# Attention scores issued only in pairs, and the maxima and masks of two short heads in one matmul each

## The chip, the cores and the metric

One core of a Trainium2 chip. The metric is the device time of one execution in microseconds; the kernel before was run three times. All times below come from those runs or from one profiled execution.

## The reference, cut to what matters

A transformer block over x of shape (4, 1024, 128): layer norm with adaptive scale and shift, causal attention with 16 heads of 8 dimensions and rotary positions, then a router over 8 experts and their feed-forward layers. The change touches the attention alone:

```python
scores = jnp.einsum('bnqh,bnkh->bnqk', q, k) / scale
scores = jnp.where(causal, scores, jnp.finfo(scores.dtype).min)
attn = jax.nn.softmax(scores, axis=-1)
ctx = jnp.einsum('bnqk,bnkh->bnqh', attn, v)
```

## The kernel before, in words

**Units.** Attention is done in 16 units of four heads each (4 batches, 4 groups of heads). q and k of a unit lie in SBUF with the four heads on 32 partitions each: heads 0 and 1 on partitions 0 to 63, heads 2 and 3 on 64 to 127. k is kept twice (`k_s[k][:, j, :]`), with only the even or only the odd heads set and zeros elsewhere, so that a matmul over one half (64 rows, `PAIR`) gives the product of one head. Two matmuls on different halves can be in the array together. q and k are split in high and low parts, and two more rows of q carry the negated row maximum, so the score matmul gives scores less their maximum.

**Two passes.** First the row maxima of unit v are found: for a block of 128 queries, score matmuls (L984) write two PSUM banks, on the diagonal a mask is added by a matmul of the identity with a bf16 mask (L989), and VectorE reduces the two banks at once (L756). This is a piece; a unit has 20 of them (`max_pieces`, L86). Where two heads fit in a bank (width 128 or 256, four pieces per unit) a piece covers four heads, otherwise two. Then VectorE splits the maxima, PE turns them (`turn_neg`, L993), and SyncE writes them into the rows of q. Second, the scores of the unit are computed again with keys as rows (`score`, L1024), ScalarE takes the exponential into `probs` (L572), GpSimd zeroes the upper part on the diagonal (L453), and PE multiplies with the values (`weigh_values`, L1006 and L1018, which also sums the rows). At the end of each half of the queries ScalarE copies the context (L580), PE turns it (`turn_context`, L999) and VectorE divides by the sums (L784, L786).

**Steps.** A unit has 12 steps (`KEYS`): 4 blocks of keys for the first 512 queries, 8 for the second 512. In a step of over 256 queries each head's scores are an item of their own, in the order of heads 0, 2, 1, 3 (halves 0, 1, 0, 1); in a narrower step an item has two heads. There are 40 items in a unit.

**What sets the order.** PE's order is written out by hand in L1061 to L1069. A step has four slots j; in slot j PE issues item j of the step, then in slot 1 the weighting of the step two before, and then the pieces, turns and transposes planned for that slot (`fill_banks`). The plan (`vector_banks`, L109) spreads the pieces of the next unit over the 48 slots of this one by estimated costs; each fill takes one of two pairs of PSUM banks in turn, so a fill waits until VectorE has read the fill before the last (`bank_of`, L969). The transposes of the context stand at a slot given by `CTX_AT` (L83). The score items go around three banks (`SCORE_RING`): item n waits until the exp of item n - 3 is done (L1038). On the 2-head items both banks are taken at once, and the wait is for the newer one.

**The two helpers that are edited.** `max_piece` loops over the heads of a bank and over the two banks: for two heads it issues four matmuls of width w and, on the diagonal, four masks of 128 columns. `score` returns at once for the second call of a packed step, and otherwise issues one matmul per call, or four for a packed item.

Of the kernel before, what the change touches and what calls it, by code (L numbers as in the profile page):

```python
# [26 lines left out]
P = 128  # L27
# [6 lines left out]
CB = CH // P  # L34
G = 4
# [3 lines left out]
PAIR = 2 * HR  # L39
# [12 lines left out]
SCORE_RING = 3  # L52
# [17 lines left out]
def score_items():  # L70

    out, begin = [], []
    for q, (_, _, off) in enumerate(KEYS):
        begin.append(len(out))
        out += [(q, hs) for hs in (((0, 1), (2, 3)) if 2 * (CH - off) <= CH else ((0,), (2,), (1,), (3,)))]
    return out, begin + [len(out)]


ITEMS, FIRST_ITEM = score_items()
NI = len(ITEMS)  # L80
SLOTS = G * NQ
VALUES_SLOT = 1
CTX_AT = [(CB * G + 1), SLOTS + 1]  # L83


def max_pieces():  # L86
# [22 lines left out]
def vector_banks():  # L109
# [9 lines left out]
    def fill(slot, kind, unit, which):  # L119
        place[kind, unit, which] = len(place)  # L120
        fills.setdefault(slot, []).append((kind, unit, which))
# [16 lines left out]
    for s in range(SLOTS * UNITS):  # L138
# [7 lines left out]
        for c in range(2):  # L146
            if s >= CTX_AT[c] and (s - CTX_AT[c]) % SLOTS == 0:
                fill(s, CTX, (s - CTX_AT[c]) // SLOTS, c)
    fill(SLOTS * UNITS, CTX, UNITS - 1, 1)
# [7 lines left out]
def build(nc, x, w_in5, cols_in, bv, wo, wgT, w1T, w3T, w2T, cT, wmod,  # L157
# [6 lines left out]
    with ExitStack() as ctx:  # L164
        def sb(name, shape, dt=F32, where=ctx):
            return where.enter_context(nc.sbuf_tensor(name, shape, dt))

        def sem(name):
            return ctx.enter_context(nc.semaphore(name))

        ps = ctx.enter_context(nc.psum_tensor("ps", [P, 8, CH], F32))
# [4 lines left out]
        identb = sb("identb", [P, P], BF16)  # L176
        maskb = sb("maskb", [P, P], BF16)
# [36 lines left out]
        q_s = [r1[f"q{k}"] for k in range(BUFS)]  # L214
# [18 lines left out]
        k_s = [r1[f"k{k}"] for k in range(BUFS)]  # L233
# [24 lines left out]
        S = {n: sem(n) for n in names}  # L258
# [669 lines left out]
        def _(pe):  # L928
            mm, tp = nc.tensor.matmul, nc.tensor.transpose
            pe.wait_ge(S["silu_c_done"], 1)  # L930
            for slot in range(6):
                last = mm(ps[:, 7, slot * B:(slot + 1) * B], wmod_sb[:, slot * D:(slot + 1) * D], silu_c[:],
                          start=True, stop=True)
# [35 lines left out]
            def bank_of(place):  # L969
                if place >= 2:  # L970
                    pe.wait_ge(S["emptied"], place - 1)
                return B_MAX + 2 * (place % 2)

            def max_piece(v, m):

                banks, qb, c0, w, part = PIECES[m]
                k = v % BUFS
                if m == 0:
                    pe.wait_ge(qk_loaded[k], 16 * UNIT_DMAS * (v // BUFS + 1))
                bank = bank_of(PLACE[PIECE, v, m])  # L980
                for i in range(len(banks[0])):
                    for n in range(2):
                        rows, j = slice(PAIR * n, PAIR * (n + 1)), banks[n][i] % 2
                        last = mm(ps[:, bank + n, i * w:(i + 1) * w], q_s[k][rows, qb * P:(qb + 1) * P],  # L984
                                  k_s[k][rows, j, c0:c0 + w], start=True, stop=True)
                if part:
                    for n in range(2):
                        for i in range(len(banks[0])):
                            last = mm(ps[:, bank + n, (i + 1) * w - P:(i + 1) * w], identb[:], maskb[:], start=False, stop=True,  # L989
                                      skip_group_check=True)  # L990
                last.then_inc(S["filled"], 1)

            def turn_neg(v, c):  # L993
# [30 lines left out]
            def score(u, q, j):  # L1024

                c, kb, off = KEYS[q]
                k, w, n = u % BUFS, CH - off, FIRST_ITEM[q] + j
                if n >= FIRST_ITEM[q + 1]:
                    return
                if kb == j == 0:  # L1030
                    pe.wait_ge(neg_loaded[c], 16 * NEG_DMAS * (u + 1))
                packed = len(ITEMS[n][1]) == 2
                if packed and j == 1:
                    return
                at = NI * u + n
                newest = at + int(packed)
                if newest >= SCORE_RING:
                    pe.wait_ge(S["score_banks_free"], newest + 1 - SCORE_RING)  # L1038
                for i in range(1 + packed):
                    for bank in range(1 + packed):  # L1040
                        h = ITEMS[n + bank][1][i]
                        rows = slice(PAIR * (h // 2), PAIR * (h // 2 + 1))
                        last = mm(ps[:, (at + bank) % SCORE_RING, i * w:(i + 1) * w],  # L1043
                                  k_s[k][rows, h % 2, kb * P:(kb + 1) * P],
                                  q_s[k][rows, c * CH + off:(c + 1) * CH], start=True, stop=True)
                        if i == int(packed):
                            last.then_inc(S["scores_ready"], 1)

            def fill_banks(slot):
                for kind, u, which in FILLS.get(slot, ()):  # L1050
                    if kind == PIECE:
                        max_piece(u, which)
                    elif kind == NEG:
                        turn_neg(u, which)
                    else:
                        turn_context(u, which)
# [4 lines left out]
            for g in range(NQ * UNITS + 2):  # L1061
                for j in range(G):
                    if g < NQ * UNITS:
                        score(*divmod(g, NQ), j)
                    if g >= 2:
                        if j == VALUES_SLOT:
                            weigh_values(*divmod(g - 2, NQ))
                        fill_banks(G * (g - 2) + j)
# [100 lines left out]
            for half in range(2):  # L1169
                last = tp(ps[:, 5, half * P:(half + 1) * P],  # L1170
                          expert_w[:, half * 2 * NB:(half + 1) * 2 * NB, :].rearrange("p n e -> p (n e)"), identf[:])
# [56 lines left out]
```

## Time and profile before

| | |
|---|---|
| median of 3 runs | 1001.53 us (1001.0 to 1001.67) |
| the profiled execution | 1001.44 us |
| its span, first to last instruction | 999.4 us |
| mean granted clock of TensorE | 0.941 |
| PE busy | 868.7 us (87%) |
| VectorE (DVE) busy | 703.6 us (70%) |
| ScalarE (ACT) busy | 526.3 us (53%) |
| GpSimd (POOL) busy | 369.7 us (37%) |

The attention stage runs from about 110 us to 620 us, the experts follow. How to read the rows: PE is the matmul side of TensorE and PEld its weight loads, which can lie beside matmuls; "x2" is the number of instructions merged in a line; a number such as L1043 is the line of the kernel that issued it. In the timeline the first number is the start in us from the span's beginning and the second the time to the end of the last of the merged instructions, so starts of following lines can lie before the end of the one ahead. The end of a matmul is modelled. A bracket names idle time ahead of the line and what ended it.

### The profile page before, as it was taken

The numbers are of one execution on the slowest core, as the hardware profiler recorded it, in microseconds if no ns is written. First come the engines' busy times: TensorE is split into PE (matmuls) and PEld (weight loads), VectorE is DVE, ScalarE is ACT, GpSimd is POOL, SyncE is SP. The second block draws the span as 40 slices with busy tenths as digits, with TensorE's granted clock in tenths as the row PEclk, the third lists the DMA queues.
The fourth block names the chain that finished last, engine by engine and source line by source line (L and its number), as shares of the span: only waits on it lengthen the run. The fifth ranks groups of instructions, "written<-read, shape, count | busy, mean of one in ns | idle before, by whom it ended". The sixth has DMA issues, their size and how long they took to land. (4 is left out here: it accounts for less than half of the span.)

```text
span 999.4 us, 15448 instructions
## 1 busy us (share of the span) xinstructions
PE 868.7 (87%) x5278; PEld 501.4 (50%) x5278; DVE 703.6 (70%) x1136; ACT 526.3 (53%) x1002; POOL 369.7 (37%) x382
## 2 busy tenths in 40 slices
PE   4777899999999999999999998664699999999997
PEld 2433444444334343444344343444587778778775
DVE  3868677777777777777777770587577777777775
ACT  3211366666666666566665667323355555555553
POOL 3673111121111211121112112564366666667664
PEclk9986699999999999999999999765799999999998
DMA  6585401110011101110111000000522212221210
GB/s 188 151 256 165 157 7 33 35 35 24 13 35 35 35 2 35 35 35 2 35 35 35 3 2 1 1 0 0 111 63 67 70 52 82 65 70 66 64 42 11
DMA packets 33256, 53.81 MB, mean 54 GB/s; under 512 B 4784, under 2 KB 14768, under 8 KB 32688
## 3 DMA queue, kind: packets, MB, share of 16 engines
q1 hardware_dynamic: 31312, 50.48, 18.0%
q10 hardware_dynamic: 1888, 2.60, 0.8%
q8 instruction: 34, 0.56, 0.2%
q14 instruction: 22, 0.18, 0.1%
HBM read 37.20 MB, written 15.34 MB: 53 GB/s over the span
## 5 line engine op out<-in xcount | busy, mean ns | idle before, releaser
L756 DVE TENSOR_REDUCE neg<-ps 128x2 f32<-128x1024 f32 (+2 forms) x320 | 349.9, 1117 | 118.9 <-PE ps L989 76.2
L572 ACT ACTIVATE probs<-ps 128x512 f32<-128x512 f32 (+2 forms) x640 | 315.2, 559 | 212.1 <-PE ps L1043 209.9
L453 POOL TENSOR_SCALAR_AFFINE_SELECT probs<-probs 128x512 f32<-128x512 f32 x128 | 81.6, 638 | 450.5 <-ACT probs L572 450.5
L514 POOL TENSOR_TENSOR gw_f<-g_f,wb 128x512 f32<-128x512 f32 x128 | 187.7, 1482 | 105.3 <-DVE g_f L888 91.8
L1043 PE MATMUL ps<-q,k 64*128 64x512 f32 (+3 forms) x768 | 189.3, 414 | 19.5 <-ACT probs L572 19.5
L984 PE MATMUL ps<-k,q 64*128 64x512 f32 (+3 forms) x768 | 165.6, 414 | 25.1 <-DVE neg L756 23.4
L1018 PE MATMUL ps<-probs,v_unit 128*32 128x512 f32 (+3 forms) x1536 | 166.0, 504 | 1.7 <-POOL probs L453 0.2
L893 DVE TENSOR_TENSOR g_lo<-gw_f,g_hi 128x512 fp32r<-128x512 f32 x128 | 117.2, 915 | 58.2 <-ACT g_hi L639 57.8
L1043 PEld LDWEIGHTS ps<-q,k 64*128 64x128 f32 x768 | 86.3, 187 | 104.4 <-ACT probs L572 76.3
L984 PEld LDWEIGHTS ps<-k,q 64*128 64x128 f32 x768 | 76.5, 194 | 101.5 <-DVE neg L756 58.7
L639 ACT ACTIVATE g_hi<-gw_f 128x512 fp32r<-128x512 f32 x128 | 80.9, 632 | 78.4 <-POOL gw_f L514 71.5
L635 ACT ACTIVATE s_f<-ps 128x512 f32<-128x512 f32 x128 | 75.9, 593 | 61.9 <-PE ps L1134 61.9
L888 DVE TENSOR_TENSOR g_f<-ps,s_f 128x512 f32<-128x512 f32 x128 | 87.5, 684 | 23.8 <-ACT s_f L635 22.5
L1132 PE MATMUL ps<-h_hi,w_hi 128*128 (+1 forms) x256 | 101.4, 396 | 1.7 <-DVE g_f L888 1.2
L1133 PE MATMUL ps<-h_lo,w_hi 128*128 (+1 forms) x256 | 101.0, 394 | 0.0
L1134 PE MATMUL ps<-h_hi,w_lo 128*128 (+1 forms) x256 | 100.9, 394 | 0.0
L989 PE MATMUL ps<-maskb,identb 128*128 128x128 bf16 x512 | 64.5, 231 | 0.0
L1143 PE MATMUL ps<-g_hi,w_hi 128*128 128x512 f32 x128 | 51.5, 403 | 8.6 <-DVE g_lo L893 8.5
L1132 PEld LDWEIGHTS ps<-h_hi,w_hi 128*128 128x128 f32 x256 | 49.0, 191 | 12.3 <-DVE g_f L888 1.4
L1133 PEld LDWEIGHTS ps<-h_lo,w_hi 128*128 128x128 f32 x256 | 49.0, 191 | 10.4
L1134 PEld LDWEIGHTS ps<-h_hi,w_lo 128*128 128x128 f32 x256 | 48.9, 191 | 10.4
L1018 PEld LDWEIGHTS ps<-probs,v_unit 128*32 128x32 f32 x1536 | 30.9, 108 | 42.4 <-issue 30.6
(109 smaller groups left out, 763.5 us busy)
## 6 DMA issues: line engine op xcount, KB each, us to landing
wb<-expert_w SPq DMA_DIRECT2D x64, 256.0 KB, 3.3
q<-q_split SPq DMA_DIRECT2D x64, 104.0 KB
k<-k_split SPq DMA_DIRECT2D x64, 96.0 KB
q_split<-qk_hi SPq DMA_DIRECT2D x16, 256.0 KB, 3.1
k_split<-qk_hi SPq DMA_DIRECT2D x16, 256.0 KB, 3.4
x_sb<-in_x SPq DMA_DIRECT2D x4, 512.0 KB, 4.8
q_split<-qk_lo SPq DMA_DIRECT2D x8, 256.0 KB, 3.3
k_split<-qk_lo SPq DMA_DIRECT2D x8, 256.0 KB, 3.5
```

The source lines that it names most:

```text
L453: nc.gpsimd.affine_select(out=tile, in_=tile, compare_op=ALU.is_ge, fill=0.0, base=0, pattern=[[0, G], [1, P]], channel_multiplier=-1).the ...
L514: nc.gpsimd.tensor_tensor(gw_f[:, f % AHEAD, :], g_f[:, f % AHEAD, :], wb[:, f // 2, :], ALU.mult).then_inc(S["gw_done"], 1)
L572: nc.scalar.activation(probs[:, q % BUFS, heads[0]:heads[-1] + 1, off:], ps[:, at % SCORE_RING, 0:len(heads) * (CH - off)].rearrange("p (h ...
L756: nc.vector.tensor_reduce(dst, src, axis=X, op=ALU.max, negate=True).then_inc(S["emptied"], 1)
L888: nc.vector.tensor_tensor(g_f[:, f % AHEAD, :], ps[:, 2 * (f % 2) + 1, :], s_f[:, f % AHEAD, :], ALU.mult).then_inc(S["g_done"], 1)
L893: nc.vector.tensor_tensor(g_lo[:, f % AHEAD, :], gw_f[:, f % AHEAD, :], g_hi[:, f % AHEAD, :].bitcast(F32), ALU.subtract).then_inc(S["glo_ ...
L984: last = mm(ps[:, bank + n, i * w:(i + 1) * w], q_s[k][rows, qb * P:(qb + 1) * P], k_s[k][rows, j, c0:c0 + w], start=True, stop=True)
L1018: last = mm(ps[32 * h:32 * h + 32, B_CTX, off:], v_unit[:, u % BUFS, kb, h, :], probs[:, q % BUFS, h, off:], start=kb == 0, stop=kb == CB ...
L1043: last = mm(ps[:, (at + bank) % SCORE_RING, i * w:(i + 1) * w], k_s[k][rows, h % 2, kb * P:(kb + 1) * P], q_s[k][rows, c * CH + off:(c + 1 ...
L1132: mm(bank, hi[:, fs], h2_hi[:, tok], start=True, stop=False)
L1133: mm(bank, hi[:, fs], h2_lo[:, tok], start=False, stop=False)
L1134: last = mm(bank, lo[:, fs], h2_hi[:, tok], start=False, stop=True)
```

## The change

- In `max_piece` the loop over the heads of a bank is gone. One matmul per half writes the scores of all heads of the bank (one or two), taking the even and the odd copy of k as one moving operand of `heads * w` columns. The mask is one matmul per bank, with the mask repeated for each head and written to the last 128 columns of each head.
- In `score` only even slots issue. A step of single-head items issues items 0 and 1 in slot 0 and items 2 and 3 in slot 2, one on each half of the array, after a wait that both banks are free. Packed steps issue what they did, in slot 0.
- `CTX_AT` moves the turn of the context by one slot, from slot 1 to slot 2 of its step, for both halves of the queries. The turn of the first 512 queries' context is planned in step 6's slots (`CTX_AT[0]`), where pairs are issued; it now stands behind the pair of slot 2 and any piece of that slot.

```diff
-CTX_AT = [(CB * G + 1), SLOTS + 1]
+CTX_AT = [CB * G + 2, SLOTS + 2]
...
-                for i in range(len(banks[0])):
-                    for n in range(2):
-                        rows, j = slice(PAIR * n, PAIR * (n + 1)), banks[n][i] % 2
-                        last = mm(ps[:, bank + n, i * w:(i + 1) * w], q_s[k][rows, qb * P:(qb + 1) * P],
-                                  k_s[k][rows, j, c0:c0 + w], start=True, stop=True)
+                heads, first = len(banks[0]), banks[0][0]
+
+                def rows(n):
+                    return slice(PAIR * n, PAIR * (n + 1))
+
+                for n in range(2):
+                    last = mm(ps[:, bank + n, 0:heads * w], q_s[k][rows(n), qb * P:(qb + 1) * P],
+                              k_s[k][rows(n), first:first + heads, c0:c0 + w], start=True, stop=True)
                 if part:
                     for n in range(2):
-                        for i in range(len(banks[0])):
-                            last = mm(ps[:, bank + n, (i + 1) * w - P:(i + 1) * w], identb[:], maskb[:], start=False, stop=True,
-                                      skip_group_check=True)
+                        dst = ps[:, bank + n, 0:heads * w].rearrange("p (h w) -> p h w", h=heads)
+                        last = mm(dst[:, :, w - P:], identb[:], maskb[:].unsqueeze(1).broadcast_to([P, heads, P]),
+                                  start=False, stop=True, skip_group_check=True)
...
-                if n >= FIRST_ITEM[q + 1]:
+                if j % 2 or n >= FIRST_ITEM[q + 1]:
                     return
                 if kb == j == 0:
                     pe.wait_ge(neg_loaded[c], 16 * NEG_DMAS * (u + 1))
-                packed = len(ITEMS[n][1]) == 2
-                if packed and j == 1:
-                    return
                 at = NI * u + n
-                newest = at + int(packed)
-                if newest >= SCORE_RING:
-                    pe.wait_ge(S["score_banks_free"], newest + 1 - SCORE_RING)
-                for i in range(1 + packed):
-                    for bank in range(1 + packed):
+                if at + 1 >= SCORE_RING:
+                    pe.wait_ge(S["score_banks_free"], at + 2 - SCORE_RING)
+                heads = len(ITEMS[n][1])
+                for i in range(heads):
+                    for bank in range(2):
...
-                        if i == int(packed):
+                        if i == heads - 1:
                             last.then_inc(S["scores_ready"], 1)
```

## Rows read from the trace of the kernel before

**Rows 1.** The page, busy time of each engine, its share of the span and instructions

```profile
PE 868.7 (87%) x5278; PEld 501.4 (50%) x5278; DVE 703.6 (70%) x1136; ACT 526.3 (53%) x1002; POOL 369.7 (37%) x382
```

**Rows 2.** Waits, 150 to 550 us: in all (us), times, longest (us)

```profile
ACT probs L572 <- PE ps L1043: 148.1, 171, 3.2
...
PEld ps L1043 <- ACT probs L572: 52.6, 84, 0.8
PEld ps L984 <- DVE neg L756: 39.3, 50, 1.1
```

**Rows 3.** Timeline, PE: start, us, operation, instructions merged; from W3 to W5

```profile
319.40 0.43 PE L1018 MATMUL ps<-probs,v_unit 128*32 128x128 f32 x8
319.76 0.50 PE L1043 MATMUL ps<-q,k 64*128 64x512 f32 x1
319.76 0.72 PE L984 MATMUL ps<-k,q 64*128 64x512 f32 x2
320.15 0.99 PE L1043 MATMUL ps<-q,k 64*128 64x512 f32 x2
320.65 0.72 PE L984 MATMUL ps<-k,q 64*128 64x512 f32 x2
321.13 0.49 PE L1043 MATMUL ps<-q,k 64*128 64x512 f32 x1
321.71 1.06 PE L1018 MATMUL ps<-probs,v_unit 128*32 128x512 f32 x8
322.71 0.66 PE L1003 MATMUL ps<-identf,cat 128*128 128x128 f32 x4
323.30 0.50 PE L1043 MATMUL ps<-q,k 64*128 64x512 f32 x1
323.30 0.67 PE L984 MATMUL ps<-k,q 64*128 64x384 f32 x2
323.90 0.28 PE L989 MATMUL ps<-maskb,identb 128*128 128x128 bf16 x2
324.11 0.50 PE L1043 MATMUL ps<-q,k 64*128 64x512 f32 x2
324.45 0.34 PE L984 MATMUL ps<-k,q 64*128 64x384 f32 x2
324.72 0.28 PE L989 MATMUL ps<-maskb,identb 128*128 128x128 bf16 x2
324.93 0.49 PE L1043 MATMUL ps<-q,k 64*128 64x512 f32 x1
325.36 1.06 PE L1018 MATMUL ps<-probs,v_unit 128*32 128x512 f32 x8
```

**Rows 4.** Timeline, ACT, the same stretch

```profile
319.50 1.58 ACT L572 ACTIVATE probs<-ps 128x512 f32<-128x512 f32 x3 [1.27 <-PE ps L1043]
320.95 0.62 ACT L580 ACTIVATE cat<-ps 128x512 f32<-128x512 f32 x1
...
323.83 0.60 ACT L572 ACTIVATE probs<-ps 128x512 f32<-128x512 f32 x1 [0.79 <-PE ps L1043]
```

**Rows 5.** Timeline, PE: short pieces in two places, and a piece of width 384

```profile
302.96 0.39 PE L984 MATMUL ps<-k,q 64*128 64x128 f32 x4
303.28 0.40 PE L989 MATMUL ps<-maskb,identb 128*128 128x128 bf16 x4
...
313.31 0.44 PE L984 MATMUL ps<-k,q 64*128 64x128 f32 x4
313.68 0.40 PE L989 MATMUL ps<-maskb,identb 128*128 128x128 bf16 x4
...
338.53 0.44 PE L984 MATMUL ps<-k,q 64*128 64x384 f32 x2
338.90 0.29 PE L989 MATMUL ps<-maskb,identb 128*128 128x128 bf16 x2
```

**Rows 6.** Timeline, DVE: a reduction of width 384

```profile
324.22 0.96 DVE L756 TENSOR_REDUCE neg<-ps 128x2 f32<-128x768 f32 x1 [0.24 <-PE ps L989]
```

## The prediction, made before the change was built

> **What bounds the kernel now.** I read the page's engine totals first, then the list of who waited for whom in the steady part of the attention stage, and then the instructions in order of time. The totals say only that TensorE (PE) is busy for most of the span [rows 1]; its ends are modelled, so that is no proof that it is the limit. The waits [rows 2] show a ring. In 400 us ScalarE waits 148.1 us for score matmuls, and PE's weight loads wait 52.6 us for ScalarE to free a score bank and 39.3 us for VectorE to free a maximum bank. No engine is saturated. What counts is PE's order, written out by hand, and what each entry in it waits for. So I price the change from the starts of successive entries, not from the engines' busy time.
>
> The order repeats in every unit (16 of them); I number the steps of a unit 0 to 11 and write W3 for weigh_values of step 3. One repeat is W3 to W5 [rows 3]. The reader should see three things there. A piece of two 64-row matmuls starts both halves together when the halves are free, as the singles of L1043 do at 324.11. A piece that is put between two singles keeps the singles apart: at 319.76 one L1043, two L984, then L1043 again at 320.15, and the same from 320.65 to 321.13. And 320.15 is no time chosen by PE: ScalarE's first exp of that run starts at 319.50 [rows 4], lasts 0.60, ends at 320.10, and PE goes on 0.05 later.
>
> **Short maxima and masks.** Four of the 20 pieces of a unit hold two heads per bank; each loses two of four matmuls and two of four masks. The columns stay the same.
> - Width 128, after a weighting or transposes: matmuls 313.31 to 313.68, 0.37 us [rows 5]. The new pair has 256 columns. A pair of 384 takes 0.37 (338.53 to 338.90), a column 0.42 ns at the granted clock by the pair of masks below, so 128 fewer give 0.32: 0.05 saved.
> - Width 128 right behind scores: 302.96 to 303.28, 0.32 us [rows 5]. A pair of 384 in that position takes 0.27 (324.45 to 324.72) [rows 3], one of 256 then 0.22: 0.10 saved.
> - Width 256: a pair of 512 is 0.05 above one of 384, 0.42, against the same two weight loads hidden behind 256 columns each. I take 0.01 for each of the two such pieces.
> - Masks: four last 0.40 [rows 5], two 0.28 [rows 3]: 0.12 for two more of 128 columns, 0.06 each, almost all of it columns (256 columns at 0.42 ns are 0.107, and I take that rate from this difference). Two masks of 256 columns stream as much, so I take nothing. The ends are 0.12 saved per piece (a wide mask as cheap as a narrow one) and 0.12 lost (the broadcast read or split write at half rate for the added columns); over 64 pieces that is 7.7 us either way. The nearest rows are the masks themselves, whose time goes with columns, hence the middle.
> Sum: 0.17 us per unit. It moves the start of everything behind it, so it passes on unless PE waits for VectorE anyway.
>
> Here the Trainium skill, TensorEngine Tiling (Array Packing), section Instruction Overhead, says more: each matmul carries an overhead of about 60 cycles. If that came on top of the columns, the 16 matmuls dropped per unit would give 16 x 25 ns = 0.4 us by its figure, an estimate, 6.4 us in all. The masks above speak against it, at 0.06 us for 128 columns. Nothing else in the sum rests on this.
>
> **Scores only in pairs.** Where no piece stands between the two singles they already run as a pair, so nothing changes except the wait. The old single waits for the exp three items back; now the first of a pair waits for the exp two items back as well, and what stands behind it on PE waits too. PE is rid of a lone single's slot where a piece stood between the two: one each in W3 to W4 and W4 to W5, one near W8.
>
> W3 to W4, before 319.40 to 321.71 = 2.31 us [rows 3]. New: the pair needs the first exp's end, so both singles start at 320.15 where the first used to start at 319.76. Score to exp is 0.53 (323.30 to 323.83) [rows 3, 4], so the next exp starts at 320.68 and ends at 321.28, and the next pair starts at 321.33. Then the piece, 0.34 behind (324.11 to 324.45) at 321.67, and warm before a weighting 0.32 (the 0.27 of 384 columns plus 0.05): W4 at 321.99. W4 also needs the context copy; it starts 0.49 after that exp (three exps last 1.58, so (1.58 - 0.60)/2) at 321.17, lasts 0.62, and W4 may follow 0.14 later as before (320.95 + 0.62 = 321.57, then 321.71), 321.93. PE is later. **+0.28 us.**
>
> W4 to W5, before 321.71 to 325.36 = 3.65 us. New, counted from W4: weighting 1.00; pair 0.34; piece of 384 with its mask 0.27 + 0.21, to 1.82; now the context transposes, which the change moved behind this pair and this piece, 0.59 (322.71 to 323.30), to 2.41; pair 0.34, to 2.75. The next masked piece needs the bank of the last one, two fills back: its mask starts at 1.61 and ends 0.28 later, the reduction starts 0.04 after and takes 0.96 [rows 6], so the bank is free at 2.89 and PE goes on at 2.94. Cold piece 0.37 and mask 0.21: W5 at 3.52. **-0.13 us**; the lone slot that goes was worth 0.43 (324.93 to 325.36), and the new wait and the colder start of that piece eat most of it. The move of the transposes costs nothing itself: they held PE for 0.59 where they stood before, and their reader on VectorE is behind them, with the next context a unit away.
>
> Around W8 the lone single at the end is followed by scores that wait for the same exp before and after, so I take nothing; both ends are 0 and the 0.33 of one slot. The other steps have fills that don't split pairs, or a weighting of about 1 us which covers the longer wait: nothing. What hides it is that weighting; without that cover a pair costs 0.05 + 0.53 + 0.60 = 1.18 us from start to start against 2 x 0.49 = 0.98, 0.20 more. There is no such cover in the first two steps of unit 0 (no weighting yet) and little in the last unit behind the narrow weightings (no pieces left): about five pairs, +1.0 us. Ends 0 and 2 us.
>
> Sum: per unit 0.28 - 0.13 - 0.17 = -0.02; over 15 like units -0.3; ends +1.0: **+0.7 us**. The profiled execution took 1001.44 us (span 999.4), the median of the runs is 1001.53, so I forecast 1002.1 us. A measurement of this kernel can tell about 0.2%, 2 us, from no change, so this is no change.
>
> **Rivals.**
> 1. Slower: PE blocked by the ring of three score banks. Place: the pair behind W3 and the one after it, which start 0.39 and 0.68 later than now. Point from which it decides: the later pieces feed VectorE late, and the piece behind the next pair finds its bank busy, so W4 to W5 gives nothing back and the 0.17 of the short pieces is swallowed by the wait before the piece that follows the turned negatives. For it: PE already waits 39.3 us for VectorE [rows 2]. Against: that wait is counted from a piece three steps earlier. Price 0.28 x 16 + 1.0 = 5.5 us: 1006.9; with only the 0.17 lost, 1004.8. Chance 0.24.
> 2. Faster: the removed lone slot in W4 to W5 comes through whole, 0.43, because the bank is free in time. 0.28 - 0.43 - 0.17 = -0.32 per unit, times 15, plus 1.0: -3.8, 997.6. For it: five slots really become four. Against: the bank count above. Chance 0.14.
> 3. Faster: the per-matmul overhead is real where matmuls are short. The four short pieces then save as much as a wide mask costing a narrow one, 0.12 each more: 7.7 us less, 994.4; with half of it 998.2. (The skill's rule named above gives 6.4 us.) Against: 0.06 per mask. Chance 0.08.
> 4. Forecast, within its small terms: 0.54. That the change does nothing because scores already run paired is part of this case.
>
> Range: rivals 1 and 2 begin where the small terms end; I leave out the far ends of 1 and 3 and go from 997.0 to 1005.5. Faster 0.23, same 0.52, slower 0.25: the forecast's case lends 0.01 each way.
>
> **What would show it.** In the profile after: W3 to W4 near 2.59 and W4 to W5 near 3.52; L1043 always as two starts within some ns; L989 as two per piece, with 0.12 us between its two starts where heads are two; ScalarE's wait for L1043 a few us up or equal; a unit as long as now within 0.1 us (W4 to the next unit's W4). The forecast is wrong if the unit moves by over 0.12 us, or if a 256-column mask pair does not last about 0.40.

## The result, and the profile after

Over eight runs each, the changed kernel took 1009.63 us (1004.97 to 1015.25) and the kernel before 1000.9 us (996.68 to 1002.07): a ratio of 1.0091, 95% interval 1.0062 to 1.012. The change made the kernel slower, by 8.7 us at the medians. The profiled execution took 1008.22 us with a span of 1006.2 us.

First the totals and the waits of the profile after, the same views as [rows 1] and [rows 2]; the score matmuls are L1043 again, the maxima are now L987, the masks L992, the weighting L1021 and the turn of the context L1006. Line numbers shift from kernel to kernel; the names of the tiles tell which is which.

```profile
PE 850.8 (85%) x5022; PEld 471.6 (47%) x5022; DVE 704.0 (70%) x1136; ACT 532.0 (53%) x1002; POOL 369.0 (37%) x382
```

```profile
ACT probs L572 <- PE ps L1043: 140.9, 170, 3.3
PEld ps L1043 <- ACT probs L572: 84.9, 121, 0.9
...
PEld ps L987 <- DVE neg L756: 34.0, 49, 1.1
```

PE has 256 matmuls less, as the code says, and 18 us less busy time. What grew is the wait of the score matmuls' weight loads for ScalarE, from 52.6 to 84.9 us. Most of that is the new joint wait, one wait for both banks of a pair: in `after_split` below, where each matmul has its own wait again, it is 65.2 us. Now the stretch W3 to W5 of a unit, the view of [rows 3].

```profile
294.15 0.43 PE L1021 MATMUL ps<-probs,v_unit 128*32 128x128 f32 x8
294.90 0.50 PE L1043 MATMUL ps<-q,k 64*128 64x512 f32 x2 [0.33 <-ACT probs L572]
295.24 0.40 PE L987 MATMUL ps<-k,q 64*128 64x512 f32 x2
296.09 0.49 PE L1043 MATMUL ps<-q,k 64*128 64x512 f32 x2 [0.45 <-ACT probs L572]
296.42 0.40 PE L987 MATMUL ps<-k,q 64*128 64x512 f32 x2
296.75 1.07 PE L1021 MATMUL ps<-probs,v_unit 128*32 128x512 f32 x8
297.74 0.50 PE L1043 MATMUL ps<-q,k 64*128 64x512 f32 x2
298.08 0.34 PE L987 MATMUL ps<-k,q 64*128 64x384 f32 x2
298.35 0.28 PE L992 MATMUL ps<-maskb,identb 128*128 128x128 bf16 x2
298.47 0.61 PE L1006 MATMUL ps<-identf,cat 128*128 128x128 f32 x4
299.01 0.49 PE L1043 MATMUL ps<-q,k 64*128 64x512 f32 x2
299.69 0.45 PE L987 MATMUL ps<-k,q 64*128 64x384 f32 x2 [0.18 <-DVE neg L756]
300.06 0.29 PE L992 MATMUL ps<-maskb,identb 128*128 128x128 bf16 x2
300.28 0.64 PE L1021 MATMUL ps<-probs,v_unit 128*32 128x512 f32 x4
```

W3 to W4 is 2.60 us (2.31 before) and W4 to W5 is 3.53 (3.65 before), as the prediction had it, and the two new waits stand in brackets where it put them. So the schedule of this stretch was read rightly. What the prediction had left out shows in a view by units: the stretches from W0 of a unit to W0 of the next, units 0, 1, 2 and 5. The columns are the stretch, its length, busy time and count of PE, PEld, DVE, ACT and POOL, the granted clock as a share of 2.4 GHz, and two of DMA (busy share, GB/s), which play no part here. Before the change (here units 0, 1, 2 and 8):

```profile
116.80:149.73 32.93, 30.41 (x231) 13.03 (x230) 23.72 (x29) 19.98 (x42) 4.81 (x8) 0.96 0.26 82
149.73:182.14 32.41, 29.89 (x236) 13.18 (x234) 24.27 (x31) 20.47 (x43) 5.44 (x9) 1.00 0.10 27
182.14:214.53 32.39, 29.89 (x237) 13.20 (x235) 24.27 (x31) 20.46 (x43) 5.45 (x10) 1.00 0.12 28
...
377.09:410.87 33.78, 31.27 (x236) 13.52 (x235) 24.25 (x31) 20.55 (x43) 5.42 (x10) 0.95 0.10 25
```

and after it:

```profile
117.37:154.45 37.08, 33.56 (x215) 12.34 (x214) 23.80 (x29) 20.89 (x43) 5.38 (x9) 0.82 0.20 60
154.45:188.23 33.78, 29.93 (x220) 11.66 (x219) 24.31 (x31) 20.77 (x43) 5.30 (x10) 0.95 0.10 25
188.23:221.67 33.44, 29.59 (x219) 11.60 (x218) 24.30 (x31) 20.29 (x42) 4.95 (x9) 0.97 0.10 24
286.53:318.97 32.44, 28.59 (x221) 11.41 (x219) 24.29 (x31) 20.79 (x43) 5.42 (x9) 1.00 0.12 27
```

At a granted clock of 1.00 a unit is 32.44 us, against 32.39 before. But units 0, 1 and 2 are 4.15, 1.37 and 1.05 us longer than before, and their clock is 0.82, 0.95 and 0.97: TensorE fell to 1.2 GHz for some us at a time. I call that a drop. The kernel before has drops too (the unit of 33.78 us), fewer here. In unit 0 there is a second thing: the clock, at 1.2 GHz when the stage begins, rose only at 125.6 us, 8.2 us behind W0, where before it rose at 119.3, 2.5 us behind; then it fell again at 129.0. The sum of the profile after against before, in us from the start of the first score matmul on: first score to W0 of unit 0 +1.26, unit 0 +4.15, units 1 to 13 +1.5, unit 14 +0.56, unit 15 up to W11 +1.3. That is 8.8 us. About 2.5 of it is schedule (1.26, 0.05 in each of 13 units, 0.56), and 6.3 stands where the clock was at 1.2 GHz: all of unit 0's, 0.8 in units 1 to 13 and unit 15's, which has a drop too. The span grew by only 6.8, as in this pair of executions the first score came 0.7 us sooner and the experts' stage was 1.3 us shorter.

### The profile page after: what moved, and what is told of

Same layout as the page of the kernel before. It is cut to its first block, busy times and chain, and to the rows that moved or that the text cites. A ratio compares the mean times of both kernels' runs of the same rounds, so it can differ in the third digit from the quotient of the medians.

```text
span 1006.2 us, 14936 instructions
## 1 busy us (share of the span) xinstructions
PE 850.8 (85%) x5022; PEld 471.6 (47%) x5022; DVE 704.0 (70%) x1136; ACT 532.0 (53%) x1002; POOL 369.0 (37%) x382
## 4 chain that ended last, share of the span: by engine, by line
PE 45%; POOL 17%; DVE 13%; issue 13%; ACT 7%; SPq 2%; DMA 1%; ACTq 1%; POOLq 0%; DVEq 0%
POOL gw_f L514 16%; PE ps L1021 14%; PE ps L1043 12%; PE ps L987 9%; DVE neg L756 8%; ACT probs L572 6%; PE ps L992 5%; PE ps L1006 1%; PE ps L1101 1%; DMA k_split<-qk_lo 1%; SPq L329 1%; PE ps L1093 1%; PE ps L958 1%; DVE xn L292 1%; ACT g_hi L639 1%
## 5 line engine op out<-in xcount | busy, mean ns | idle before, releaser
L572 ACT ACTIVATE probs<-ps 128x512 f32<-128x512 f32 (+2 forms) x640 | 320.5, 555 | 215.1 <-PE ps L1043 209.0
L1043 PE MATMUL ps<-q,k 64*128 64x512 f32 (+3 forms) x768 | 153.1, 423 | 42.7 <-ACT probs L572 42.4
L987 PE MATMUL ps<-k,q 64*128 64x512 f32 (+2 forms) x640 | 147.8, 458 | 27.6 <-DVE neg L756 25.9
L1021 PE MATMUL ps<-probs,v_unit 128*32 128x512 f32 (+3 forms) x1536 | 169.6, 515 | 0.3 <-POOL probs L453 0.2
L1043 PEld LDWEIGHTS ps<-q,k 64*128 64x128 f32 x768 | 68.6, 188 | 140.4 <-ACT probs L572 123.3
L987 PEld LDWEIGHTS ps<-k,q 64*128 64x128 f32 x640 | 63.4, 194 | 110.9 <-issue 55.9
L992 PE MATMUL ps<-maskb,identb 128*128 128x128 bf16 (+1 forms) x384 | 64.6, 252 | 0.0
L1021 PEld LDWEIGHTS ps<-probs,v_unit 128*32 128x32 f32 x1536 | 30.7, 109 | 42.6 <-issue 31.0
```

Of the source, the lines that this page charges most:

```text
L572: nc.scalar.activation(probs[:, q % BUFS, heads[0]:heads[-1] + 1, off:], ps[:, at % SCORE_RING, 0:len(heads) * (CH - off)].rearrange("p (h ...
L987: last = mm(ps[:, bank + n, 0:heads * w], q_s[k][rows(n), qb * P:(qb + 1) * P], k_s[k][rows(n), first:first + heads, c0:c0 + w], start=Tru ...
L992: last = mm(dst[:, :, w - P:], identb[:], maskb[:].unsqueeze(1).broadcast_to([P, heads, P]), start=False, stop=True, skip_group_check=True)
L1021: last = mm(ps[32 * h:32 * h + 32, B_CTX, off:], v_unit[:, u % BUFS, kb, h, :], probs[:, q % BUFS, h, off:], start=kb == 0, stop=kb == CB ...
```

## The experiments

Two questions: which part of the change brings the time, and is it the schedule or the clock? All kernels are compared with runs of the kernel before on the same chip. Units are measured from W0 to W0 by the starts of the weighting matmuls. "Steady unit" is the median of units 2 to 13.

**One part alone.** `merge_only` has the new `max_piece` and the rest from before, `pairs_only` the new `score` and the rest from before, `pairs_ctx` the new `score` and the new `CTX_AT`.

> Only the merged maxima and masks, scores issued singly as before, context turned where it was. Theory C (clock): the change lost its time where TensorE ran at half clock at the start of the attention stage, units 0 to 2 (37.1, 33.8 and 33.4 us against 32.9, 32.4, 32.4 before), because PE had less to do there. If the merge is what makes PE too idle, this kernel has the long unit 0 (over 35 us) and is 3 to 8 us slower than before. If the pairs are, unit 0 stays at 32.9 and this kernel is 1 to 3 us faster (0.11 to 0.17 us per unit). Rival S (schedule, the theory of the prediction): no effect of the clock beyond chance, so 1 to 3 us faster in either case.

> Only the scores in pairs; pieces and context turn as before. Theory C: if the pairs lower PE's activity enough, units 0 to 2 are long by several us and the kernel is 6 to 12 us slower; if the merge does, they are not, and only the schedule shows: W3 to W4 near 2.6 us, W4 to W5 near 3.8, a unit of 32.6 (+0.2), so +3 to +5 us with the ends. Rival S: +3 to +5 us.

> Scores in pairs and the context turn one slot later, pieces as before. Against pairs_only it tells what the move of the turn is worth: W4 to W5 3.5 instead of 3.8 us, a unit of 32.5, 1 us or so less than pairs_only in all. Theory C as for pairs_only. Rival S: +2 to +3 us against before.

Measured: `merge_only` 1002.3 us, ratio 1.0006 (0.9992 to 1.002); `pairs_only` 1025.65 us, 1.0238 (1.0213 to 1.0264); `pairs_ctx` 1017.75 us, 1.0182 (1.0142 to 1.0223). So the merge does not hurt: its steady unit is 32.30 us, 0.10 less than before. But it had drops in units 1, 11 and 12, which took that back, and the 1 to 3 us less that both theories had for it did not come. The pairs bring the loss, and a larger one than either theory had (12 us at most). The moved turn is worth 0.08 us per unit without a drop (32.55 in `pairs_ctx`, 32.63 in `pairs_busy` below); the 8 us between these two kernels come mainly from the drops, ten in `pairs_ctx` and fifteen in `pairs_only`. One unit of `pairs_only`, by the view of windows, in the steps W10 to W11, W11 to W0 and W0 to W1:

```profile
317.21:320.45 3.24, 2.83 (x24) 1.22 (x22) 2.31 (x4) 2.17 (x4) 0.40 (x1) 1.00 0.02 5
320.45:323.96 3.51, 2.93 (x25) 1.49 (x23) 1.92 (x2) 2.89 (x7) 0.84 (x2) 0.79 0.18 49
323.96:327.54 3.58, 3.58 (x29) 1.51 (x30) 2.42 (x6) 0.43 (x1) 0.67 (x2) 0.73 0.80 185
```

By the record of the granted clock each unit from 1 to 13 has that drop, and at one place: it begins 1.9 to 2.2 us behind W11. Units 0 and 1 have one more each, 0.9 and 1.2 us behind W3. The drop behind W11 makes the two steps 3.51 and 3.58 us long, where they are 2.91 and 2.65 without it. All but the first of the units 1 to 13 are 34.1 us long. What PE does just ahead of it:

```profile
318.36 0.50 PE L1040 MATMUL ps<-q,k 64*128 64x512 f32 x2
318.80 0.28 PE L996 MATMUL ps<-identf,neg_split 128*32 128x128 f32 x1
319.49 0.44 PE L984 MATMUL ps<-k,q 64*128 64x384 f32 x2 [0.41 <-DVE neg L756]
...
321.45 0.45 PE L1040 MATMUL ps<-q,k 64*128 64x384 f32 x2
322.48 0.80 PE L1040 MATMUL ps<-q,k 64*128 64x256 f32 x4 [0.58 <-ACT probs L572]
```

Two waits within 4 us, and the drop begins at 322.51. The first is that of the piece behind the turned negatives: it is not for them but for the bank of the piece ahead of them, which VectorE still reduces. The second is for the exp ahead of a packed step. The kernel before has the same two waits in the same place, and its drops in units 7 and 8 begin 1.77 and 2.08 us behind W11; the changed kernel's in units 0, 1 and 10 at 1.96, 2.20 and 2.33, and its other one in unit 0 begins 1.21 us behind W3. The other turn of a unit stands ahead of W3, and the wait behind it is 0.88 us. The three waits in the kernel before:

```profile
318.21 0.50 PE L984 MATMUL ps<-k,q 64*128 64x256 f32 x4 [0.88 <-DVE neg L756]
...
340.24 0.44 PE L984 MATMUL ps<-k,q 64*128 64x384 f32 x2 [0.41 <-DVE neg L756]
...
343.23 0.51 PE L1043 MATMUL ps<-q,k 64*128 64x256 f32 x4 [0.58 <-ACT probs L572]
```

**More work ahead of the stage.** `after_twice` issues the max matmuls of the pieces filled ahead of the stage twice, to bring the clock up earlier:

```diff
-                for n in range(2):
+                for n in list(range(2)) * (2 if PLACE[PIECE, v, m] < EXTRA else 1):
                     last = mm(ps[:, bank + n, 0:heads * w], q_s[k][rows(n), qb * P:(qb + 1) * P],
```

> The changed kernel with the max matmuls of every piece that is filled ahead of the stage (the first entry of the plan) issued twice, the second time over the first; nothing but PE's activity is added, at a place where PE waits for VectorE. Theory C: the clock comes up earlier, unit 0 falls from 37.1 us to near 33, and the kernel is 3 to 8 us faster than the changed one, 1001 to 1006 us. Rival S: the same or slightly slower than the changed kernel, 1009 us, since work was added.

A miss: 1016.32 us, ratio 1.0156 (1.0134 to 1.0178). The first score came at 115.4 us instead of 110.4, since PE at 1.2 GHz was no longer hidden behind VectorE there: from 95 to 105 us VectorE is busy for 8.40 us, in the changed kernel for 9.71. The clock rose at 124.5 us, 2.1 us behind W0 where the changed kernel has 8.2, so unit 0 fell from 37.08 to 34.61 us; but `after_again` below, with no work added, has 34.92. The other units have five more drops, all behind W11. The test did not touch the weak places of the units.

**The wait filled.** The wait behind the turned negatives can be filled: the turn uses one of its two banks, and the other is free. No result is computed from what these matmuls write.

```diff
                    ).then_inc(S["filled"], 1)
+                for _ in range(2):
+                    mm(ps[:, bank + 1, :], identb[:], maskb[:].unsqueeze(1).broadcast_to([P, CB, P]), start=True, stop=True)
```

> pairs_only (scores in pairs, pieces and turn as before), and behind each turn of the negatives, where PE waits 0.6 to 1.1 us for VectorE, two matmuls of constants into the second bank of that pair, which nobody reads; that work is no part of the result. Theory C: in pairs_only TensorE fell to 1.2 GHz once in 14 of the 16 units, always at W11 + 1.9 to 2.2 us, behind a stretch that holds that wait and the one for the exp; with the wait filled the drops go, units fall from 34.1 to 32.6 us and the kernel from 1025.7 to 1002 to 1006 us. Rival R (the pairs themselves are slow, whatever the clock): 1025 us or more, units stay at 34.1.

> The changed kernel with the same two constant matmuls behind each turn. Theory C: drops in units 0 to 2 and 10 go except the stretch at the very start; 1009.6 falls to 1001 to 1004 us. Rival R: 1009 us or a little more.

> merge_only (merged maxima and masks alone) with the same constant matmuls. Theory C: its drops in units 1, 11 and 12 go, units stay at 32.30 us, 997 to 999.5 us, faster than both kernels. Rival R: the same as merge_only, 1002 us.

> The kernel before with the same constant matmuls. Theory C: its drops in units 7 and 8 go, 998 to 1001 us. Rival R: 1001 to 1002 us.

Measured: `pairs_busy` 1007.1 us, ratio 1.008 (1.0047 to 1.0113); `after_busy` 1003.92, 1.0029 (1.0018 to 1.004); `merge_busy` 996.78, 0.9956 (0.9937 to 0.9976); `before_busy` 998.21, 0.9964 (0.9945 to 0.9983). None of the four profiles has a drop in units 0 to 14. The same place in `pairs_busy`, then one of its units:

```profile
344.17 0.28 PE L996 MATMUL ps<-identf,neg_split 128*32 128x128 f32 x1
344.29 0.59 PE L999 MATMUL ps<-maskb,identb 128*128 128x512 bf16 x2
344.86 0.45 PE L984 MATMUL ps<-k,q 64*128 64x384 f32 x2
...
347.85 0.50 PE L1042 MATMUL ps<-q,k 64*128 64x256 f32 x4 [0.58 <-ACT probs L572]
```

```profile
283.47:316.10 32.63, 29.52 (x241) 12.48 (x239) 24.43 (x31) 20.77 (x43) 5.45 (x9) 1.00 0.12 27
```

The wait for the exp is still there and the clock stays. Matmuls that compute nothing made the kernel 18.5 us faster. That is rival R gone, and theory C shown in this: drops cost the time, and filling the wait takes them away. 1007.1 is 1 us above what was expected: unit 0 took 35.3 us, because the clock rose only at 125.1 us. The filling does not settle every execution: two of the seven of `pairs_busy` took 1014.8 and 1016.0 us at a mean clock of 0.930, the others 1005.7 to 1007.2 at 0.938 to 0.941. And the profiled execution of `after_busy` is the shortest of its twelve, at 0.944; seven of the twelve ran at 0.935 to 0.937, and no profile shows where.

**Which wait.** The same constant matmuls behind only one of the two turns of a unit. The turn with `c == 0` stands between W2 and W3, the one with `c == 1` between W10 and W11.

> pairs_only with the constant matmuls behind the turn of the first 512 queries' negatives alone (step 4, PE's wait of 1.1 us). Theory C, with the place: all drops at W11 + 1.9 to 2.2 us follow a stretch from W10 + 1.7 on, which this wait is not part of, so those stay (units near 34.1 us) and only the drops at W3 + 1 in units 0 and 1 go: 1020 to 1025 us. Rival A (any added activity of PE in the unit will do): drops go, 1004 to 1009 us, as in pairs_busy.

> pairs_only with the constant matmuls behind the turn of the second 512 queries' negatives alone (step 10, PE's wait of 0.6 us). Theory C: the drops at W11 + 2 go in all units, those behind W3 in units 0 and 1 may stay: units of 32.6 us, 1005 to 1010 us. Rival A: the same. A third reading, that both waits must be filled, has 1015 us or more.

`pairs_busy_c0`: 1022.31 us, ratio 1.0195 (1.0168 to 1.0223), a drop 2.32 us behind W11 in each of units 2 to 13, units of 34.13 us. `pairs_busy_c1`: 1014.51 us, 1.0127 (1.0093 to 1.016), none behind W11, but in units 0, 4, 5 and 12 a drop that begins 0.8 to 1.3 us behind W3; the steady unit is 32.64 us. So each wait has its own drop, which begins 1.9 to 2.5 us behind the end of the wait ahead of W3 and 2.7 to 3.3 us behind that of the one ahead of W11, and added work helps only where the wait is: rival A falls. `pairs_busy_c1` lies between the 1010 us of theory C and the 1015 of the third reading; the third reading, that both waits must be filled, fits better, since drops behind W3 came in units that had none in `pairs_only`.

**The joint wait.** `after_split_busy` gives each matmul of a pair its own wait again; `after_split` is the same without the constant matmuls.

```diff
-                if at + 1 >= SCORE_RING:
-                    pe.wait_ge(S["score_banks_free"], at + 2 - SCORE_RING)
                 heads = len(ITEMS[n][1])
                 for i in range(heads):
                     for bank in range(2):
+                        if i == 0 and at + bank >= SCORE_RING:
+                            pe.wait_ge(S["score_banks_free"], at + bank + 1 - SCORE_RING)
```

> after_busy with the wait for the score banks split: each of the pair's two matmuls waits for its own bank, as the singles did, still side by side in PE's order. Theory W (what is left of the loss against before_busy is the longer wait for the ring of three banks): W3 to W4 falls from 2.60 to near 2.40 us, first score to W0 of unit 0 from 7.0 to near 5.8, a unit of 32.25 us, 999 to 1001.5 us, 3 to 4 us under after_busy. Rival L (the loss comes from the merged matmuls or the moved turn): nothing changes, 1004 us.

> The changed kernel once more, unaltered, on the chip and beside the runs of the kernel before that the others here are compared with. All theories: 1007 to 1012 us. Theory C: its units again hold drops of the clock, and all of them begin at W3 + 1 or W11 + 1.7 to 2.4 us; in which units may differ.

Measured: `after_split_busy` 995.51 us, ratio 0.9939 (0.9918 to 0.9959); `after_again` 1009.11 us, 1.0058 (1.0032 to 1.0083). W3 to W4 with the split wait:

```profile
284.78 0.43 PE L1023 MATMUL ps<-probs,v_unit 128*32 128x128 f32 x8
285.14 0.90 PE L1045 MATMUL ps<-q,k 64*128 64x512 f32 x2
285.54 0.73 PE L987 MATMUL ps<-k,q 64*128 64x512 f32 x2
286.02 0.98 PE L1045 MATMUL ps<-q,k 64*128 64x512 f32 x2
286.52 0.72 PE L987 MATMUL ps<-k,q 64*128 64x512 f32 x2
287.17 0.64 PE L1023 MATMUL ps<-probs,v_unit 128*32 128x512 f32 x4
```

2.39 us, where 2.40 was expected. The steady unit is 32.23 us (32.45 in `after_busy`), first score to W0 is 5.70 us (6.97). Theory W is right; the kernel came 3.5 us under the expected range. In the profiles the attention stage explains 5.2 of the 8.5 us of span between the two; the other 3.3 lie ahead of the first score and behind the stage, where nothing was changed. But the medians too are 8.4 us apart (on different chips, with the kernel before 1.3 us the other way), so calling this the scatter of two executions would not do; it stays open. The drops of `after_again` are in units 0, 1 and 6, and again behind W3 or W11. Against the changed kernel's first profile they moved, but the time stayed.

**Why more drops.** One more pair of runs.

> The changed kernel with the wait for the score banks split, one matmul one bank, and no constant matmuls. It tells whether the longer wait brings the drops or the merge and the moved turn do. Theory D (the joint wait is what opens the way to drops, by the slow first steps and PE's idle time behind W3): unit 0 near 33 us, at most two or three drops in all as in the kernel before, 996 to 1000 us. Rival P (drops depend only on where the weak stretches behind W10 and W2 fall from unit to unit, which any change of a unit's length shifts): any number of drops, so 997 us without and up to 1010 us with many; units without a drop 32.2 us either way.

> The kernel before, unaltered, for a second profile of it: how many drops it has and where. Theory D: two to four, the steady ones beginning at W11 + 1.7 to 2.4 us again, unit 0 near 33 us; 1000 to 1003 us. Rival P: the same places, but the number may differ from run to run; what it cannot have is a drop elsewhere in a unit than behind W3 or W11.

`after_split`: 1003.57 us, ratio 1.0002 (0.9986 to 1.0018). `before_again`: 1003.69 us, 1.0018 (0.9995 to 1.0042). The first units of `after_split`:

```profile
116.63:151.14 34.51, 32.12 (x215) 12.77 (x214) 23.73 (x29) 20.37 (x43) 5.39 (x9) 0.90 0.26 82
151.14:184.20 33.06, 30.68 (x219) 12.45 (x218) 24.20 (x31) 19.85 (x42) 4.85 (x9) 0.97 0.09 22
184.20:216.44 32.24, 29.87 (x221) 12.35 (x219) 24.18 (x31) 20.48 (x43) 5.44 (x9) 1.00 0.12 28
```

It has six drops, in units 0, 5 and 10, one behind W3 and one behind W11 each time, to within 0.02 us at the same places. `before_again` had none in units 0 to 14 where `before` had two. Theory D falls for the units: without the joint wait the drops are no fewer than with it. Rival P stands as far as it goes: in units 0 to 14 the weak places are the same in all these kernels. It had no drop elsewhere, and `before_again` has one in unit 15, 0.4 us behind W0. How often a drop comes of a weak place differs from kernel to kernel, from none to one in each unit, and the kernel before had two in one profile and none in the other, with units of the same length. What decides it in a given unit I have not shown, and I would not forecast the number for a new kernel.

One thing may go with the joint wait. In the seven profiles of kernels without it the clock rose 2.1 to 2.9 us behind the first W0. In the nine with it, four have 1.7 to 2.2 us, and five 7.5 to 8.2 (the changed kernel, `pairs_ctx`, `pairs_busy` and its two halves). The late rise costs about 2.4 us: unit 0 takes 35.3 us in `pairs_busy` and 32.66 in `after_busy`, neither with a drop in it, and 0.2 of that is how much their steady units differ. That the wait brings it is not shown.

The split kernel without its filled waits is no faster than the kernel before, though its units at full clock are 0.16 us shorter; with them it is 0.6% faster. `merge_busy` and `after_split_busy` can't be told apart by their intervals, nor either from `before_busy`. All three beat the two kernels of this study.

## Why the prediction was wrong

- **The step that failed** is the one that is not there. Every term was priced at the granted clock of the rows it was read from, 0.42 ns a column, and the sum took for granted that the changed kernel would have that clock everywhere. The totals of before gave a mean clock of 0.941 and its units two of 33.3 to 33.8 us; I read one unit and multiplied. What the runs showed in its place: in the first pair of profiles 6.3 of the 8.8 us of the attention stage stand where the clock was at 1.2 GHz, 4.15 of them in unit 0. In the medians, filling the waits takes 5.7 us from the changed kernel (1009.63 to 1003.92) and 2.7 to 3.4 us from the kernel before (1000.9 or 1001.6 to 998.21). So the filled waits explain 2 to 3 us of the difference of 8.7, and the schedule 2.6 (below); some 3 us stay open (last point). In `pairs_only` the filled waits explain 18.5 us.
- **Its own signs** would have passed it: the steady unit moved by 0.05 us, under the 0.12 that was to count against it, and the masks last 0.40. They looked at a steady unit alone. One sign failed: ScalarE's wait for score matmuls fell from 148.1 to 140.9 us, where it was to be equal or a few us up.
- **W3 to W4**: 2.60 us, predicted 2.59. **W4 to W5**: 3.53, predicted 3.52. Both right in size. For the first `after_split_busy` shows the cause: 2.39 without the joint wait. W4 to W5 stays at 3.53 there, and it is 3.59 where the turn of the context was not moved (`pairs_busy`). So the pairs are worth 0.05 of its gain and the moved turn 0.06, where the prediction had the lone slot for all of it and nothing for the move.
- **Short pieces**: W0 to W1 became 0.06 us shorter (0.05 predicted) and W8 to W9 0.06 (0.10 predicted). The pair of two-head masks lasts 0.39 to 0.40 us as forecast, no time saved. `merge_only` has 0.10 us per unit instead of 0.17. The Trainium skill's overhead of about 60 cycles per matmul (TensorEngine Tiling (Array Packing), Instruction Overhead), added to the columns as the prediction tried it, would have given 0.4; the trace does not agree. The same section says that a matmul of one column takes as long as one of 60. Read so, as a least time, it gives nothing for matmuls of 128 columns, and the masks agree.
- **The unit**: +0.05 us in place of -0.02. **The ends**: first score to W0 was priced within "about five pairs, +1.0 us". It alone is 1.26 us, as the first steps run at 1.2 GHz, where a pair takes 1.48 us from start to start and not the 1.18 I took (the rows below, of the changed kernel's first steps); unit 14 adds 0.56. The schedule therefore costs about 1.3 + 0.6 + 0.7 = 2.6 us in place of 0.7 (14 units at 0.05 are the last term). The ends lie within the 0 to 2 us that they were given, and the price of a pair in them was mis-sized by the clock.

```profile
110.41 0.80 PE L1043 MATMUL ps<-q,k 64*128 64x512 f32 x2
111.89 0.79 PE L1043 MATMUL ps<-q,k 64*128 64x512 f32 x2 [0.68 <-ACT probs L572]
113.37 0.69 PE L1043 MATMUL ps<-q,k 64*128 64x384 f32 x2 [0.69 <-ACT probs L572]
```

- **Rival 1** had the right sign and mechanism, the joint wait, but the wrong deciding point: W4 to W5 did give back. By `after_again` against `after_split`, 1009.11 and 1003.57, that wait costs 5.5 us, and the step lengths hold nearly all of it: 0.22 us in each of 14 units, 1.27 ahead of the first W0, 0.4 to 0.6 in each of the last two units. That this is the very figure the rival was given is in part luck, since that figure was the distance from the kernel before, which is 8.7. In my sum it was set off against the gains of the other edits. They are real too, 0.16 us per unit (32.39 to 32.23), but `after_split` is no faster than the kernel before; the six drops in its profile are what can take them back. **Rivals 2 and 3** did not happen.
- Still open: 5.7 us lie between `after_busy` and `before_busy` at their medians, where neither profile has a drop in units 0 to 14, and step lengths account for some 2.6 of them. The clock may hold the rest: the twelve executions of `before_busy` ran at 0.940 to 0.942, those of `after_busy` at 0.935 to 0.944. No profile of a slower one was taken. A late rise in unit 0, as in `pairs_busy`, is a candidate.

One more reading of the two traces. A piece of two 512-column matmuls beside a lone single lasts 0.72 us (319.76 in [rows 3]), behind a pair 0.40 (295.24 after the change). The longer one is no slower work: one of its matmuls starts beside the single on the free half, the other 0.33 us later on the single's half. What the pairs can gain is the lone single's slot, and not this. The Trainium skill, TensorE: Matmul & The Clock Gate, section The mechanism, says that a weight load is pulled ahead of matmuls in flight when it goes to another row group or to the background buffer. The trace fits the second case: the pair below holds both halves from 294.90 on, and the weight loads of the piece behind it start 0.11 us later, while the 512 columns of the pair alone take 0.21 by the rate of 0.42 ns.

```profile
294.90 0.19 PEld L1043 LDWEIGHTS ps<-q,k 64*128 64x128 f32 x2 [0.60 <-ACT probs L572]
295.01 0.19 PEld L987 LDWEIGHTS ps<-k,q 64*128 64x128 f32 x2
```

## What to carry to other kernels

Where PE is coupled to other engines by short waits, read the granted clock unit by unit before multiplying one unit's saving: a drop costs 1.2 to 1.5 us here (32.64 to 33.8 behind W3, 32.63 to 34.1 behind W11), about what the merge gains in the whole stage. A wait for two buffers at once should be split into one wait per buffer if the work behind it can start with one; here that is worth about 5 us. And idle time of PE that nobody can use may be worth filling with matmuls into a free bank, placed in the wait itself: extra matmuls ahead of the stage cost 7 us (`after_twice`), and constant ones in one of two waits left the drops of the other.

## What was not expected of the hardware

Constant matmuls that lengthen no step of units 1 to 13 (they add 0.3 to 0.5 us to unit 14) made kernels 3 to 18 us faster. Drops came behind waits of PE of 0.4 to 0.9 us, not behind a long pause. In units 0 to 14 they began at one of two places of a unit, each to within 0.6 us in every kernel. In `pairs_busy_c0` one came in each of twelve units in a row at 2.32 us behind W11, yet in the kernel before, with the same waits there, in two units or in none. And more work in a stretch at 1.2 GHz (`after_twice`) only made that stretch longer: the clock rose 2.1 us behind W0, as in profiles with no work added.
